# Mask and output biases loaded as single rows and spread by TensorE, first loads issued from two queues: a perceiver block on eight cores

## The chip, the cores and the metric

The kernel runs on the eight cores of one Trainium2 chip, each core on its own four of the 32 batches, with no exchange between them. The metric is the device time of the slowest core in microseconds (us).

## The reference, cut to what matters

Three residual layers act on `x` (32 batches, 32 rows, width 256):

```python
x = x + xattn(layernorm(x), ctx, ctx, mask, Wq, bq, Wk, bk, Wv, bv, Wo, bo)   # 257 keys a batch, 16 heads
x = x + attn(layernorm(x), Wq, Wk, Wv, Wo, bo2)                               # 32 rows, rotary, causal
x = x + ffn(layernorm(x), gate_w, w1, w2)                                      # 8 experts, capacity 8, hidden 1024
# in xattn: att = q k^T / sqrt(16); att = where(mask == 0, -inf, att); softmax; out @ Wo.T + bo
```

The mask is one row of 257 numbers for each batch, the same for every head and query. Each output bias is one row of 256.

## The kernel before, in words

Each engine runs one hand-written list of instructions, and semaphores order them: TensorE (`block.tensor`), ScalarE (`block.scalar`), GpSimd (`block.gpsimd`), VectorE (`block.vector`), and SyncE (`block.sync`), which issues every load in one queue. A core holds its 4 batches of 32 rows as 128 partitions, so the first two layers are done once and not in tiles; loops run over b (4 batches), c (two halves of the width) and, in the cross attention, over i = 0..15, where a step is one batch and four heads (`scores(i)` on TensorE, `maximum(i)` on VectorE, `exps(i)` on ScalarE). P is 128, KEYS 257, KP 258.

SyncE's list (L299 to L320) is: x, the first part of the constants (`cst`, 71 KB: column biases, identity, head mask), `wk` (256 KB), the context of batch 0 (`ctxT`, 258 KB), `wq`, `wv`, the mask of batch 0 (read 128 times, once for each partition, 129 KB), the context of batch 1, the rest of the constants (225 KB), the contexts of batches 2 and 3, the mask of the other three batches (again once for each partition, 387 KB), `late` (weights of the later layers, 1.3 MB), `bo_b` (both output biases, for each partition, 256 KB), and the expert weights `w1`, `w2` of 1 MB each.

The front of the kernel runs so. VectorE and GpSimd normalise x (L865 to L868, `deviation(0)`), TensorE turns it with the identity (L443) and does the first half of the key products of batch 0 (L448, `AHEAD`; operands are split in a high and a low part, so eight matmuls), then the query products (L453), the second half of the key products (L456), and `values(0)` (L459), which waits for `wvL` from GpSimd. ScalarE's list (L687 to L702) is: high part of `wk`, of context 0, copy of the turned x, high part of `wv`, `qtH` twice (query products plus bias), `keys(0, 0)`, context 1, `keys(0, 1)`, `values(0)`, context 2. VectorE's list (L863 to L939) is: the low parts of `wk` and context 0, `mask_terms` of batch 0 (the mask as 0 or the most negative number, in bf16), then for both c `qtL`, `query_block`, `keys`, `query_block`, then `maximum(0)`, `maximum(1)`, `mask_terms` of batches 1 to 3, the query blocks and keys of batch 1, and `maximum(2)`. `maximum` subtracts the mask term from the scores and takes the row's maximum. GpSimd (L814 to L824) does the low parts of `wv` and of contexts 1 to 3, and query blocks of batches 2 and 3; later it adds the output biases to the two residuals (L829 `xb`, L831 `x1b`), and `deviation(1)` ahead of the second layer, whose result VectorE's `diagonal` (L996) and TensorE's L528 wait for. The first output product is L508 (value bias times Wo) and L512.

Of the kernel before, what the change touches and what calls it, by code (L numbers as in the profile page):

```python
# [25 lines left out]
KP = KEYS + 1  # L26
# [63 lines left out]
F32_MAX = float(np.finfo(np.float32).max)  # L90
# [16 lines left out]
def perceiver(nc, a, out):  # L107
    with ExitStack() as ctx:
        def sb(name, shape, dt=F32):
            return ctx.enter_context(nc.sbuf_tensor(name, shape, dt))  # L110
# [61 lines left out]
        mask_i, mask_all = laid("mask_i", 0, [B, KP], I32), laid("mask_all", B * KP, [B, KP], BF16)  # L172
        kblk = laid("kblk", 0, [C, B, 8 * S])
# [10 lines left out]
        bo_b = sb("bo_b", [P, 2, D])  # L184
# [10 lines left out]
        xb, x1, x1b, xT2 = sb("xb", [P, D]), sb("x1", [P, D]), sb("x1b", [P, D]), sb("xT2", [P, C, P])  # L195
# [20 lines left out]
        d_mask = [sem(f"d_mask{n}") for n in range(2)]  # L216
# [5 lines left out]
        pool_i = sig("pool_i", ["eps", "power", "vz", "ones"])  # L222
        pool_w = sig("pool_w", ["wvL", "ctx1", "ctx2", "ctx3", "causal8", "bv"])
        pool_q = sig("pool_q", [f"{z}{b}{c}" for b in (2, 3) for z in "HL" for c in range(C)])
        pool_x = sig("pool_x", ["xbo", "x1b"])
        dve_i = sig("dve_i", ["zeros", "mask0", "mask1", "vlast", "xb"])
        dve_c = sig("dve_c", ["wkL", "ctx0"])
# [58 lines left out]

        value_bank = (obk, tb[1], kv[0], kv[1])
# [11 lines left out]
        def _(sp):  # L299
            sp.dma_start(x_sb[:], a["x"]).then_inc(d_x, 16)  # L300
            sp.dma_start(cst[:, 0:EARLY], a["consts"][:, 0:EARLY]).then_inc(d_early, 16)
            sp.dma_start(wk[:], a["wk"]).then_inc(d_wk, 16)

            def load_context(b):
                sp.dma_start(ctxT[:, :, b], a["ctx"][b]).then_inc(d_ctx[b], 16)  # L305

            load_context(0)
            sp.dma_start(wq[:], a["wq"]).then_inc(d_wq, 16)
            sp.dma_start(wv[:], a["wv"]).then_inc(d_wv, 16)

            sp.dma_start(mask_i[:, 0], a["mask"][0:KP].partition_broadcast(P)).then_inc(d_mask[0], 16)
            load_context(1)
            sp.dma_start(cst[:, EARLY:], a["consts"][:, EARLY:]).then_inc(d_cst, 16)
            for b in range(2, B):
                load_context(b)
            sp.dma_start(mask_i[:, 1:].rearrange("p b k -> p (b k)"), a["mask"][KP:].partition_broadcast(P)).then_inc(d_mask[1], 16)
            sp.dma_start(late[:], a["late"]).then_inc(d_late, 16)
            sp.dma_start(bo_b[:].rearrange("p j n -> p (j n)"), a["bo"].partition_broadcast(P)).then_inc(d_bo, 16)
# [21 lines left out]
        def _(pe):  # L340
# [117 lines left out]
            pe.wait_ge(*act_w("wvH"))  # L458
            values(0, low=pool_w("wvL"))  # L459
# [48 lines left out]
            product(sbk[2][:, 0:D], [(bv_rep[:, j], wo[:, j]) for j in range(C)]).then_inc(pe_c.sem, 1)  # L508
# [55 lines left out]
            for c in range(C):  # L564
                pe.wait_ge(*act_s(f"rep{c}"))
                mm(score[c][:, 0:P], ri_rep[:, c].rearrange("p h d -> p (h d)"), ident, start=True, stop=True
                   ).then_inc(pe_ss.sem, 1)
            for j in range(C):
                pe.wait_ge(*dve_s(f"att{j}"))
                m = mm(sbk[2][:, 0:D], att2[:, j].rearrange("p b q -> p (b q)"), wo2[:, j], start=(j == 0), stop=(j == C - 1))  # L570
# [84 lines left out]
        def _(act):  # L655
            A = act.activation

            def context(b):
                act.wait_ge(d_ctx[b], 16)
                A(ctxH[:, :, b], ctxT[:, :, b], ACT.Copy).then_inc(act_c.sem, 1)  # L660
# [30 lines left out]
            A(xT1[:, 1], tb[1][:, 0:P], ACT.Copy).then_inc(act_xT.sem, 1)  # L691
            act.wait_ge(d_wv, 16)
# [97 lines left out]
        def _(pool):  # L790
# [3 lines left out]
            pool.memset(vz[:], 0.0).then_inc(pool_i.sem, 1)  # L794
# [20 lines left out]
            deviation(0)  # L815
            pool.wait_ge(*act_w("wvH"))
# [24 lines left out]
        def _(dve):  # L841
# [32 lines left out]
            def mask_terms(n, b):  # L874

                dve.wait_ge(d_mask[n], 16)
                TS(mask_all[:, b], mask_i[:, b], 0.0, -F32_MAX, ALU.is_equal, ALU.mult).then_inc(dve_i.sem, 1)
# [39 lines left out]
            mask_terms(0, slice(0, 1))  # L917
# [10 lines left out]
            for p in range(9):  # L928
# [3 lines left out]
                if p == 0:  # L932
                    mask_terms(1, slice(1, B))
# [47 lines left out]
            dve.wait_ge(*pool_x("xbo"))  # L981
            TT(xb[:], sbk[2][:, 0:D], xb[:], ALU.add).then_inc(dve_i.sem, 1)
# [72 lines left out]
            dve.wait_ge(*pool_x("x1b"))  # L1055
            summed(x2[:], sbk[2][:, 0:D], x1b[:], 2).then_inc(dve_s.sem, 1)
# [115 lines left out]
```

## Time and profile before

| | |
|---|---|
| median of 2 runs | 89.21 us (88.79 to 89.62) |
| the profiled execution, its own time | 88.61 us |
| its span on the slowest core (core 2) | 86.8 us, the eight cores 84.4 to 86.8 |
| granted TensorE clock, core 2 | 0.961 of full speed |
| busy, core 2 | PE 71.7 us (83%), DVE 47.2, ACT 35.1, POOL 18.6 |
| DMA | 21.42 MB in 4985 packets, mean 247 GB/s |
| largest piece of the chain that ended last | DMA of `mask_i`, 11% |

The span runs from the first to the last instruction of a core; the time lies 1.8 us above it. PE is TensorE's matmuls, DVE VectorE, ACT ScalarE, POOL GpSimd, SPq SyncE's queue of DMA issues. A row of a timeline tells the start in us, the duration, the engine, the line of the kernel, the output and inputs, their shapes, how many were merged, and in brackets how long the engine had been idle and what ended that.

### The profile page before, as it was taken

The numbers are of one execution on the slowest core, as the hardware profiler recorded it, in microseconds if no ns is written. First come the engines' busy times: TensorE is split into PE (matmuls) and PEld (weight loads), VectorE is DVE, ScalarE is ACT, GpSimd is POOL, SyncE is SP. The second block draws the span as 40 slices with busy tenths as digits, with TensorE's granted clock in tenths as the row PEclk, the third lists the DMA queues.
The fourth block names the chain that finished last, engine by engine and source line by source line (L and its number), as shares of the span: only waits on it lengthen the run. The fifth ranks groups of instructions, "written<-read, shape, count | busy, mean of one in ns | idle before, by whom it ended". The sixth has DMA issues, their size and how long they took to land.

```text
span 86.8 us, 1910 instructions; the slowest of 8 cores (84.4 to 86.8 us)
## 1 busy us (share of the span) xinstructions
PE 71.7 (83%) x741; PEld 49.6 (57%) x744; DVE 47.2 (54%) x160; ACT 35.1 (40%) x91; POOL 18.6 (21%) x32
## 2 busy tenths in 40 slices
PE   4950999874879999999758839987899999999960
PEld 1300999774759999987547313652475225458520
DVE  1214248679886778278668999457584013005040
ACT  5023256680578479672010776431208225202000
POOL 6020323999970000000042630000200000000000
PEclk9999579999999999999999996599999999999999
DMA  1899899989999999999999999999999960000001
GB/s 32 109 240 218 68 217 358 245 281 263 307 370 355 359 370 306 343 389 362 298 332 317 332 328 332 351 328 336 317 355 374 336 260 11 0 0 0 8 0 60
DMA packets 4985, 21.42 MB, mean 247 GB/s; under 512 B 496, under 2 KB 2160, under 8 KB 2800
## 3 DMA queue, kind: packets, MB, share of 16 engines
q1 hardware_dynamic: 4976, 21.30, 78.5%
q8 instruction: 6, 0.10, 0.5%
q14 instruction: 3, 0.02, 0.1%
HBM read 21.16 MB, written 0.13 MB: 245 GB/s over the span
## 4 chain that ended last, share of the span: by engine, by line
PE 53%; DVE 18%; DMA 11%; SPq 8%; ACT 3%; issue 2%; POOL 1%; DVEq 0%
DMA mask_i<-in_mask 11%; PE kv L352 6%; PE sbk L352 6%; PE sbk L624 4%; PE kv L605 4%; SPq L305 4%; PE kv L624 4%; PE sbk L347 4%; PE tb L409 3%; PE obk L426 2%; PE sbk L605 2%; PE obk L605 2%; DVE rs L1017 2%; PE sbk L553 2%; DVE roped L1021 2%
## 5 line engine op out<-in xcount | busy, mean ns | idle before, releaser
L678 ACT ACTIVATE probs<-scored,nmax 128x257 f32<-128x257 f32 x16 | 8.0, 505 | 6.9 <-DVE nmax L895 6.8
L352 PE MATMUL kv<-ctxH,wkH 128*128 128x258 f32 x16 | 3.9, 330 | 4.4 <-ACT ctxH L660 2.7
L895 DVE CUSTOM_DVE_ANT_0 scored<-sbk,mask_all 128x257 f32<-128x257 f32 x16 | 6.2, 421 | 2.3 <-PE sbk L352 2.0
L810 POOL TENSOR_TENSOR var<-mv,eps 128x1 f32<-128x1 f32 x3 | 0.6, 189 | 31.2 <-DVE mv L849 31.2
L347 PE MATMUL obk<-zeros 128*128 128x512 bf16 x13 | 5.0, 551 | 1.2 <-DVE zeros L863 1.2
L352 PEld LDWEIGHTS kv<-ctxH,wkH 128*128 128x128 f32 x16 | 2.9, 222 | 4.8 <-issue 4.8
L409 PE MATMUL tb<-cst,probs 128*128 128x128 f32 x32 | 4.9, 274 | 0.4 <-ACT probs L678 0.4
L352 PE MATMUL sbk<-kH,qblkH 128*128 128x258 f32 x16 | 5.2, 322 | 0.0
L881 DVE SCALAR_TENSOR_TENSOR kL<-kv,cst,kH 128x258 fp32r<-128x258 f32 x8 | 3.6, 481 | 2.3 <-ACT kH L664 2.3
L799 POOL TENSOR_TENSOR ctxL<-ctxT,ctxH 128x516 fp32r<-128x516 f32 x3 | 4.1, 1377 | 3.1 <-ACT ctxH L660 3.0
L347 PE MATMUL sbk<-zeros 128*128 128x512 bf16 x14 | 4.6, 467 | 0.2 <-issue 0.2
L352 PE MATMUL sbk<-kL,qblkH 128*128 128x258 f32 x16 | 4.5, 283 | 0.0
L352 PE MATMUL sbk<-kH,qblkL 128*128 128x258 f32 x16 | 4.5, 282 | 0.0
L685 ACT ACTIVATE pT<-tb 128x512 f32<-128x512 f32 x6 | 3.5, 588 | 1.3 <-PE tb L409 1.3
L409 PEld LDWEIGHTS tb<-cst,probs 128*128 128x128 f32 x32 | 3.7, 143 | 0.6 <-issue 0.6
L728 ACT ACTIVATE kblk<-roped,cst 128x128 f32<-128x128 f32 x8 | 2.6, 390 | 3.6 <-DVE roped L1021 3.6
L347 PEld LDWEIGHTS obk<-zeros 128*128 128x128 bf16 x14 | 1.7, 127 | 3.6 <-issue 1.9
L352 PE MATMUL kv<-ctxH,wkL 128*128 128x258 f32 x16 | 3.7, 316 | 0.0
L624 PE MATMUL sbk<-w,hidT 128*32 128x256 f32 x64 | 3.7, 380 | 0.0
L605 PE MATMUL kv<-w,xin 128*32 128x512 f32 x32 | 3.6, 595 | 0.0
L624 PE MATMUL kv<-w,hidT 128*32 128x256 f32 x64 | 3.6, 379 | 0.0
L352 PE MATMUL kv<-ctxL,wkH 128*128 128x258 f32 x16 | 3.2, 294 | 0.4 <-POOL ctxL L799 0.4
(213 smaller groups left out, 174.5 us busy)
## 6 DMA issues: line engine op xcount, KB each, us to landing
w<-in_w SPq DMA_DIRECT2D x16, 1024.0 KB, 20.3
late<-in_late SPq DMA_DIRECT2D x1, 1288.0 KB, 12.3
ctxT<-in_ctx SPq DMA_DIRECT2D x4, 258.0 KB, 9.0
mask_i<-in_mask SPq DMA_DIRECT2D x1, 387.0 KB, 9.7
wk<-in_wk SPq DMA_DIRECT2D x1, 256.0 KB, 4.3
wq<-in_wq SPq DMA_DIRECT2D x1, 256.0 KB, 5.7
wv<-in_wv SPq DMA_DIRECT2D x1, 256.0 KB, 5.9
bo_b<-in_bo SPq DMA_DIRECT2D x1, 256.0 KB, 13.9
```

The costliest lines, as they stand in the source:

```text
L305: sp.dma_start(ctxT[:, :, b], a["ctx"][b]).then_inc(d_ctx[b], 16)
L347: mm(bank[:], zeros[:, 0:P], zeros[:], start=True, stop=True)
L352: m = mm(out, *terms[n], start=(n == 0), stop=(n == len(terms) - 1))
L409: m = pe.transpose(tb[p % 2][:, o:o + P], probs[:, p % 2, gg, kt * P:(kt + 1) * P], ident)
L605: m = mm(o[Q * j:Q * (j + 1), :], xin[:, c, e], w1[e][:, c, n * 512:(n + 1) * 512], start=(c == 0), stop=(c == C - 1))
L624: m = mm(y_bank[g][Q * j:Q * (j + 1), 0:D], hidT[g][:, k, Q * j:Q * (j + 1)], w2[e][:, k], start=(k == 0), stop=(k == HC - 1))
L678: A(probs[:, p % 2, i % 2, 0:KEYS], scored[:, i % RING], ACT.Exp, bias=nmax[:, i:i + 1], scale=-1.0, accum_out=rsum[:, b, g:g + 1]).then_i ...
L685: A(pT[:, p % 2].rearrange("p g k n -> p (g k n)"), tb[p % 2][:], ACT.Copy).then_inc(act_t.sem, 1)
L728: A(kblk[:, c].rearrange("p b (h k) -> p b h k", h=8)[:, :, h], roped[:, 0, c].rearrange("p (b k) -> p b k", b=B), ACT.Copy, scale=k_("hea ...
L799: TT(ctxL[:, :, b], ctxT[:, :, b], f32(ctxH[:, :, b]), ALU.subtract).then_inc(pool_w.sem, 1)
L881: STT(kL[:, c, b], kv[c][:, 0:KP], bk[:, c:c + 1], f32(kH[:, c, b]), ALU.add, ALU.subtract).then_inc(dve_k.sem, 1)
L895: dve.tensor_tensor_reduce(scored[:, i % RING], sbk[i % 3][:, 0:KEYS], mask_all[:, i // G, 0:KEYS], -1.0, 3e38, ALU.add, ALU.min, accum_ou ...
```

## The change

The masks of all four batches (1032 integers) and the two output biases (512 numbers) are loaded as one row each into one partition. GpSimd turns the mask row into a bf16 row. TensorE multiplies a row of ones (128 columns, one partition) with each batch's mask row into one PSUM bank, and ScalarE (batches 3 and 2) and VectorE (batches 0 and 1) copy the four banks to `mask_all`. The output biases become one more matmul in each output product; GpSimd's two additions go. Context 0, the first constants, the mask row and the bias row are issued from ScalarE's queue, ahead of ScalarE's work; the order of the rest on SyncE changes. GpSimd's clearing of `vz` moves from the start to after its query blocks.

```diff
+        mask_row = laid("mask_row", 3 * B * KP // 2 + 4, [B, KP], BF16)
-        bo_b = sb("bo_b", [P, 2, D])
+        bo_row = sb("bo_row", [1, 2, D])
+        ones_row = sb("ones_row", [1, P], BF16)
+        mask_bank = (*sbk, obk)
@@ sync
             sp.dma_start(x_sb[:], a["x"]).then_inc(d_x, 16)
-            sp.dma_start(cst[:, 0:EARLY], a["consts"][:, 0:EARLY]).then_inc(d_early, 16)
             sp.dma_start(wk[:], a["wk"]).then_inc(d_wk, 16)
-            load_context(0)
             sp.dma_start(wq[:], a["wq"]).then_inc(d_wq, 16)
             sp.dma_start(wv[:], a["wv"]).then_inc(d_wv, 16)
-            sp.dma_start(mask_i[:, 0], a["mask"][0:KP].partition_broadcast(P)).then_inc(d_mask[0], 16)
-            load_context(1)
+            for b in range(1, B):
+                sp.dma_start(ctxT[:, :, b], a["ctx"][b]).then_inc(d_ctx[b], 16)
             sp.dma_start(cst[:, EARLY:], a["consts"][:, EARLY:]).then_inc(d_cst, 16)
-            for b in range(2, B):
-                load_context(b)
-            sp.dma_start(mask_i[:, 1:].rearrange("p b k -> p (b k)"), a["mask"][KP:].partition_broadcast(P)).then_inc(d_mask[1], 16)
             sp.dma_start(late[:], a["late"]).then_inc(d_late, 16)
-            sp.dma_start(bo_b[:].rearrange("p j n -> p (j n)"), a["bo"].partition_broadcast(P)).then_inc(d_bo, 16)
@@ tensor
             for c in range(C):
                 product(kv[c][:, 0:KP], key_terms(0, c), AHEAD)
+            pe.wait_ge(*pool_i("mask"))
+            for b in range(B):
+                mm(mask_bank[b][:, 0:KP], ones_row[:], mask_row[0:1, b], start=True, stop=True).then_inc(pe_m.sem, 1)
...
             pe.wait_ge(*act_w("wvH"))
+            pe.wait_ge(*act_m("mask3"))
             values(0, low=pool_w("wvL"))
...
-            product(sbk[2][:, 0:D], [(bv_rep[:, j], wo[:, j]) for j in range(C)]).then_inc(pe_c.sem, 1)
+            pe.wait_ge(*pool_i("ones"))
+            pe.wait_ge(d_bo, 16)
+            product(sbk[2][:, 0:D], [(bv_rep[:, j], wo[:, j]) for j in range(C)] + [(ones[0:1], bo_row[0:1, 0])]
+                    ).then_inc(pe_c.sem, 1)
...
+            mm(sbk[2][:, 0:D], ones[0:1], bo_row[0:1, 1], start=True, stop=False)
@@ scalar
+            act.dma_start(ctxT[:, :, 0], a["ctx"][0]).then_inc(d_ctx[0], 16)
+            act.dma_start(cst[:, 0:EARLY], a["consts"][:, 0:EARLY]).then_inc(d_early, 16)
+            act.dma_start(mask_i[0:1].rearrange("p b k -> p (b k)"), a["mask"][None]).then_inc(d_mask, 16)
+            act.dma_start(bo_row[:].rearrange("p j n -> p (j n)"), a["bo"][None]).then_inc(d_bo, 16)
...
             A(xT1[:, 1], tb[1][:, 0:P], ACT.Copy).then_inc(act_xT.sem, 1)
+            for b in (3, 2):
+                act.wait_ge(*pe_m(f"mask{b}"))
+                A(mask_all[:, b], mask_bank[b][:, 0:KP], ACT.Copy).then_inc(act_m.sem, 1)
             act.wait_ge(d_wv, 16)
@@ gpsimd
-            pool.memset(vz[:], 0.0).then_inc(pool_i.sem, 1)
+            pool.memset(ones_row[:], 1.0).then_inc(pool_i.sem, 1)
...
             deviation(0)
+            pool.wait_ge(d_mask, 16)
+            pool.tensor_scalar(mask_row[0:1], mask_i[0:1], 0.0, -BF16_MAX, ALU.is_equal, ALU.mult).then_inc(pool_i.sem, 1)
...
-            pool.wait_ge(d_bo, 16)
-            TT(xb[:], x_sb[:], bo_b[:, 0], ALU.add).then_inc(pool_x.sem, 1)
+            pool.memset(vz[:], 0.0).then_inc(pool_i.sem, 1)
             deviation(1)
-            TT(x1b[:], x1[:], bo_b[:, 1], ALU.add).then_inc(pool_x.sem, 1)
@@ vector
-            mask_terms(0, slice(0, 1))
+            for b in range(2):
+                dve.wait_ge(*pe_m(f"mask{b}"))
+                dve.tensor_copy(mask_all[:, b], mask_bank[b][:, 0:KP]).then_inc(dve_i.sem, 1)
...
-                    mask_terms(1, slice(1, B))
...
-            dve.wait_ge(*pool_x("xbo"))
-            TT(xb[:], sbk[2][:, 0:D], xb[:], ALU.add).then_inc(dve_i.sem, 1)
+            TT(xb[:], sbk[2][:, 0:D], x_sb[:], ALU.add).then_inc(dve_i.sem, 1)
...
-            summed(x2[:], sbk[2][:, 0:D], x1b[:], 2).then_inc(dve_s.sem, 1)
+            summed(x2[:], sbk[2][:, 0:D], x1[:], 2).then_inc(dve_s.sem, 1)
```

## Rows read from the trace of the kernel before

**Rows 1.** The chain that ended last: start, duration, what; core 2.

```profile
8.06 9.72 DMA mask_i<-in_mask
...
17.81 0.90 DVE mask_all L877
...
42.05 0.88 PE obk L512 x4
...
45.45 0.75 DVE diagonal L996
```

**Rows 2.** Timeline of VectorE on core 2, 12 to 23 us.

```profile
12.08 0.35 DVE L921 SCALAR_TENSOR_TENSOR qtL<-tb,cst,qtH 128x128 f32<-128x128 f32 x1 [0.41 <-ACT qtH L697]
12.35 0.41 DVE L885 TENSOR_TENSOR qblkH<-qtH,cst 128x256 fp32r<-128x256 f32 x1
...
16.23 0.41 DVE L895 CUSTOM_DVE_ANT_0 scored<-sbk,mask_all 128x257 f32<-128x257 f32 x1
...
22.33 0.41 DVE L895 CUSTOM_DVE_ANT_0 scored<-sbk,mask_all 128x257 f32<-128x257 f32 x1
```

**Rows 3.** Timeline of ScalarE on core 2, 0 to 13 us.

```profile
0.74 1.28 ACT L688 ACT_TABLE_LOAD   x1 [0.74 <-PEq L1159]
5.95 0.63 ACT L688 ACTIVATE wkH<-wk 128x512 fp32r<-128x512 f32 x1 [3.93 <-DMA wk<-in_wk]
7.85 0.63 ACT L660 ACTIVATE ctxH<-ctxT 128x516 fp32r<-128x516 f32 x1 [1.27 <-DMA ctxT<-in_ctx]
...
9.37 0.63 ACT L693 ACTIVATE wvH<-wv 128x512 fp32r<-128x512 f32 x1 [0.73 <-DMA wv<-in_wv]
11.60 0.37 ACT L697 ACTIVATE qtH<-tb,cst 128x128 fp32r<-128x128 f32 x1 [1.60 <-PE tb L352]
...
12.47 0.47 ACT L664 ACTIVATE kH<-kv,cst 128x258 fp32r<-128x258 f32 x1
```

**Rows 4.** Timeline of TensorE on core 2.

```profile
5.48 0.41 PE L385 MATMUL tb<-cst,xn 128*128 128x128 f32 x2 [0.29 <-DVE xn L868]
8.58 0.77 PE L352 MATMUL kv<-ctxH,wkH 128*128 128x258 f32 x2 [2.69 <-ACT ctxH L660]
...
10.44 1.73 PE L352 MATMUL tb<-xT,wq 128*128 128x128 f32 x8
...
46.34 0.46 PE L528 MATMUL tb<-diagonal,ones 128*128 128x128 f32 x2 [0.37 <-DVE diagonal L996]
```

**Rows 5.** Timeline of TensorE on core 1, the same products.

```profile
7.64 0.48 PE L352 MATMUL kv<-ctxH,wkH 128*128 128x258 f32 x2 [1.69 <-ACT ctxH L660]
...
8.68 1.05 PE L352 MATMUL tb<-xT,wq 128*128 128x128 f32 x8
```

**Rows 6.** Timeline of VectorE on core 3, 11 to 22 us.

```profile
11.38 0.35 DVE L921 SCALAR_TENSOR_TENSOR qtL<-tb,cst,qtH 128x128 f32<-128x128 f32 x1 [1.68 <-ACT qtH L697]
...
13.45 1.26 DVE L885 TENSOR_TENSOR qblkH<-qtH,cst 128x256 fp32r<-128x256 f32 x1
...
16.98 0.86 DVE L877 TENSOR_SCALAR mask_all<-mask_i 128x774 bf16<-128x774 int32 x1
...
21.47 0.41 DVE L895 CUSTOM_DVE_ANT_0 scored<-sbk,mask_all 128x257 f32<-128x257 f32 x1
```

**Rows 7.** Timeline of SyncE's queue on core 2: DMA issues.

```profile
2.11 0.62 SPq L305 DMA_DIRECT2D ctxT<-in_ctx  x1
...
8.06 1.80 SPq L316 DMA_DIRECT2D mask_i<-in_mask  x1
```

**Rows 8.** Groups of GpSimd by form: count, busy, mean ns, idle before.

```profile
L799 POOL TENSOR_TENSOR ctxL<-ctxT,ctxH 128x516 fp32r<-128x516 f32 x3 | 4.1, 1377 | 3.1 <-ACT ctxH L660 3.0
...
L794 POOL MEMSET vz<- 128x1024 f32 x1 | 1.0, 952 | 0.0
...
L831 POOL TENSOR_TENSOR x1b<-x,bo_b 128x256 f32<-128x256 f32 x1 | 0.7, 722 | 0.0
L827 POOL COPY bv_rep<-cst 128x256 f32<-128x256 f32 x1 | 0.4, 397 | 0.0
```

More of the change, by code:

```diff
@@ L87, in __call__ @@
         return self.sem, self.at[step]
-F32_MAX = float(np.finfo(np.float32).max)
+BF16_MAX = float(np.uint32(0x7F7F0000).view(np.float32))
 VALUES_AT = {4: 2, 6: 3}
@@ L194, in perceiver @@
         att = sb("att", [P, C, P])
-        xb, x1, x1b, xT2 = sb("xb", [P, D]), sb("x1", [P, D]), sb("x1b", [P, D]), sb("xT2", [P, C, P])
+        xb, x1, xT2 = sb("xb", [P, D]), sb("x1", [P, D]), sb("xT2", [P, C, P])
         rc, swapped, rs = sb("rc", [P, 2, C, P]), sb("swapped", [P, 2, C, P]), sb("rs", [P, 2, C, P])
@@ L215, in perceiver @@
             sem(n) for n in ("d_x", "d_early", "d_cst", "d_wk", "d_wq", "d_wv", "d_late", "d_bo", "d_out"))
-        d_mask = [sem(f"d_mask{n}") for n in range(2)]
+        d_mask = sem("d_mask")
         d_ctx = [sem(f"d_ctx{b}") for b in range(B)]
@@ L221, in perceiver @@
         name = "{}{}".format
-        pool_i = sig("pool_i", ["eps", "power", "vz", "ones"])
+        pool_i = sig("pool_i", ["eps", "power", "row", "ones", "mask", "vz"])
         pool_w = sig("pool_w", ["wvL", "ctx1", "ctx2", "ctx3", "causal8", "bv"])
         pool_q = sig("pool_q", [f"{z}{b}{c}" for b in (2, 3) for z in "HL" for c in range(C)])
-        pool_x = sig("pool_x", ["xbo", "x1b"])
         dve_i = sig("dve_i", ["zeros", "mask0", "mask1", "vlast", "xb"])
+        act_m = sig("act_m", ["mask3", "mask2"])
+        pe_m = sig("pe_m", [f"mask{b}" for b in range(B)])
         dve_c = sig("dve_c", ["wkL", "ctx0"])
@@ L393, in scores @@
                     pe.wait_ge(*(dve_q if b < 2 else pool_q)(f"L{b}{g // 2}"))
+                if i < 2:
+                    pe.wait_ge(*dve_i(f"mask{i}"))
                 if i >= 3:
@@ L567, in _ @@
                    ).then_inc(pe_ss.sem, 1)
+            mm(sbk[2][:, 0:D], ones[0:1], bo_row[0:1, 1], start=True, stop=False)
             for j in range(C):
                 pe.wait_ge(*dve_s(f"att{j}"))
-                m = mm(sbk[2][:, 0:D], att2[:, j].rearrange("p b q -> p (b q)"), wo2[:, j], start=(j == 0), stop=(j == C - 1))
+                m = mm(sbk[2][:, 0:D], att2[:, j].rearrange("p b q -> p (b q)"), wo2[:, j], start=False, stop=(j == C - 1))
             m.then_inc(pe_ss.sem, 1)
@@ L873, in _ @@
             context(0)
-            def mask_terms(n, b):
-                dve.wait_ge(d_mask[n], 16)
-                TS(mask_all[:, b], mask_i[:, b], 0.0, -F32_MAX, ALU.is_equal, ALU.mult).then_inc(dve_i.sem, 1)
+            for b in range(2):
+                dve.wait_ge(*pe_m(f"mask{b}"))
+                dve.tensor_copy(mask_all[:, b], mask_bank[b][:, 0:KP]).then_inc(dve_i.sem, 1)
             def keys(b, c):
@@ L892, in maximum @@
                     dve.wait_ge(*dve_i(f"mask{i // G}"))
+                if i == 2 * G:
+                    dve.wait_ge(*act_m("mask2"))
                 if i >= RING:
@@ L1054, in _ @@
             dve.wait_ge(*pe_ss("projected"))
-            dve.wait_ge(*pool_x("x1b"))
-            summed(x2[:], sbk[2][:, 0:D], x1b[:], 2).then_inc(dve_s.sem, 1)
+            summed(x2[:], sbk[2][:, 0:D], x1[:], 2).then_inc(dve_s.sem, 1)
             dve.wait_ge(*dve_s("x2"))
```

2 lines of the change are left out of this document (removed).

## The prediction

> **What bounds the kernel now.** I read the list of cores first: the slowest, core 2, spans 86.8 us, and the profiled time is 88.61. Then the chain of waits, in order of time, since shares of busy time (PE 83%) say nothing of one stage. Its first long piece is no engine: the chain stands on the load of the mask of batches 1 to 3, issued at 8.06 and landed 9.72 later, and goes on through VectorE's conversion of it, 0.90 us [rows 1]. Third I read VectorE's timeline there. `maximum(1)` is issued at 16.23 and done near 16.65 [rows 2], the conversion starts at 17.81: 1.16 of wait and 0.90 of work, 2.06 us, in which VectorE does nothing else, while the query blocks and keys of batch 1 stand behind it. TensorE in turn waits for those keys. From there to the end TensorE is nearly full, so the rest of the program follows the moment at which `maximum(2)` starts, 22.33 on core 2 [rows 2]. I call this moment T3 and work out how it moves; what comes after it moves along, but for two edits further on.
>
> The front of VectorE's list is not bound by the mask of batch 0 on this core: `qtL` at 12.08 was released by ScalarE's `qtH` [rows 2], and that by TensorE's query products [rows 3]. These stand behind the first key products, released at 8.58 by context 0 [rows 4], for which ScalarE had waited until 7.85 [rows 3]. So T3 has three parts: when the first key products start (8.58), from there to `qtL` (3.50), and from `qtL` to T3 (10.25, 2.06 of it the mask).
>
> **The first loads.** ScalarE's queue issues context 0 first. On SyncE it was fourth, at 2.11, an issue takes 0.62 [rows 7], and x, the first constants and `wk` lay ahead of it. It can land up to 1.37 us earlier by the time of issue alone. Against that, both queues feed the same transfers: x, `wk` and context 0 are 642 KB together, where 713 KB had landed by 7.85. And the first constants (71 KB) now come behind context 0; TensorE's turning of x needs them, and stands ahead of the key products. It took 0.41 at 5.48 [rows 4] and now becomes late rather than early. Bounds for the start of the key products: 6.5 (the two us that lay between `wk` at 5.95 and context 0 at 7.85 [rows 3] gone) to 8.9 (context 0 unmoved, the turning 0.3 behind it). I take 7.5, nearer to the middle: 1.1 earlier. ScalarE's four issues end near 3 us at 0.62 each, its table load of 1.28 follows, 4.3 us, and `wk` landed at 5.95 [rows 3]: hidden, with 1.6 us to spare. At 1.80 each, the longest issue [rows 7], they would end at 7.9, the table load at 9.2, and `wkH` would be 3 us late.
>
> The Trainium skill speaks against this part: "DMA: Bandwidth & Descriptors", Issuing engines are not separate DMA queues, says that loads issued by several engines run on the same DMA engines and interleave, so that only the sequencer's issue time is saved. No run here shows the two queues yet; by that rule context 0 lands no earlier than the bytes allow, which is the third rival below.
>
> **The mask's new way.** The row is 4 KB. It is third in ScalarE's queue and I let it land with the first constants, near 7.1. GpSimd's conversion of 1032 numbers on one partition is in no row. Bounds: the clearing of 1024, 0.95 us, and twice the two-input operation on 516, 2.75; a copy of 256 takes 0.40, so 1.6 for 1032 [rows 8]. I take 1.5 (a copy has one input, as this has): the row is there at 8.6. TensorE reaches it after its eight key products, which take 1.86 at the half clock (8.58 to 10.44 [rows 4]) or 1.04 at the full one (7.64 to 8.68 on core 1 [rows 5]). Which clock is granted cannot be known; core 1, idle for 1.69 before, kept the full one, core 2, idle for 2.69, did not. I take the mean, 1.45: 8.95, so the row is just in time, 0.35 to spare. A mask matmul has as many columns (258) as a key product: 0.13 to 0.23 each by the same rows, and below these if one pass is cheaper; four cost 0.7 and stand on the path. They end at 9.65.
>
> Now ScalarE: masks 3 and 2 are copied ahead of `wvH` and `qtH`. A PSUM read of 258 columns takes 0.47, `wvH` 0.63 [rows 3]; neighbours overlap by nearly 0.1 (`qtL` at 12.08 for 0.35, the next at 12.35 [rows 2]), so 0.1 for the semaphore, 0.37 + 0.37 + 0.54: `qtH` starts at 11.05. TensorE's first four query products need 0.5 to 0.9 after 9.65 (eight in 1.05 to 1.73 [rows 4, 5]) and are hidden here; the path has changed from TensorE to ScalarE. `qtL` follows 0.48 later, as at 11.60 and 12.08 [rows 2, 3]: 11.53, that is 0.55 earlier than before. So of the 1.1 gained by the loads half is given back. VectorE's two mask copies, 0.8 together, lie in its wait for `qtH`; if that cover is gone they cost 0.8. `values(0)` now waits for `mask3` and, behind ScalarE's delay, for `wvL`; its results are needed only at the first `attend`, so I cost it at nothing; if it held up `scores(0)`, which follows in TensorE's list, the query blocks of VectorE until 16 would still cover some 2 us.
>
> From `qtL` to T3, without the mask's wait and work, core 2 took 10.25 - 2.06 = 8.2, core 3 took 21.47 - 11.38 - 0.86 = 9.2 [rows 6]. The difference is query blocks that last 1.26 [rows 6] and not 0.41 [rows 2] when GpSimd works beside them. With `wvH` delayed to just ahead of `qtH`, GpSimd's `wvL` now falls on the first query block, so I take 9.2, and keep 8.2 to 9.7. T3 comes to 11.53 + 9.2 = 20.73, against 22.33: 1.6 us earlier.
>
> The Trainium skill, "GPSIMD Engine Reference", Key points, says that GpSimd shares its SBUF interface with VectorE and contends with instructions that have two SBUF inputs. The trace agrees (0.41 against 1.26 for the same operation), and by that rule this is where a part of the gain is lost.
>
> **The biases.** One more fp32 matmul of 256 columns ahead of the first output product: L512 does four in 0.88 [rows 1], so 0.22, on the path. The same matmul in the second layer stands ahead of the wait for `att2`, where TensorE is idle: nothing, 0.2 if it is not. GpSimd's `x1b` goes, 0.72 us [rows 8], which ran beside VectorE's `diagonal`, 0.75 us [rows 1]. TensorE waited 0.37 for that [rows 4]; alone `diagonal` should take under 0.3, and then the second key product of that layer, done 0.37 before, is the later one: gain 0.37 (0 if the length has another reason). `xb` on GpSimd and the moved clearing of `vz` lie far from the path. The loads shrink by 0.77 MB of 21.4; no expert weight was waited for, so that gives nothing at the end.
>
> **The sum.** T3 -1.6, bias matmul +0.22, `diagonal` -0.37: -1.75 us. 88.61 - 1.75 = 86.86 by the profiled execution; the median of the runs lies 0.60 above it, 89.21, so 87.46, rounded to 87.5. That is 1.9% below. About 2% is what a measurement of this kernel can tell from no change.
>
> **Rivals.** (1) The clock stays full and the loads come early: key products at 6.5, 1.04 for them, 0.52 for the masks, if the mask row is as early; `qtH` at 9.5, T3 at 19.2: 3.1 earlier, in sum -3.3, 85.9 us. For it: core 1's clock; against it: the constants behind context 0, and GpSimd's conversion, which must end by 7.5. (2) Slower than before: the mask row is late. Nothing ahead of it hides the wait: TensorE's query products, ScalarE's `wvH` and `qtH` and with them everything stand behind it. It starts to cost from 8.95, gives the forecast's gain back at 10.7, and with a landing at 9 (as a small transfer among large ones, or after slow issues at 1.80) and a conversion of 2.75 it ends at 11.75, 2.8 late: 87.5 + 2.8 = 90.3 us. Against it: only 329 KB stand ahead of it in its queue. (3) Two queues win nothing at the start, as the skill's rule has it: key products at 8.58, 1.1 later than I take, and the mask's way costs what it costs, 87.5 + 1.1: 88.6 us. For it: the bytes ahead of context 0 hardly shrink. (4) The wait on the mask was a cover for another: the keys of batch 1 from ScalarE are as late. On core 3, where no mask wait was, they were not; that would leave 88.3.
>
> **How the numbers follow.** Forecast 0.47, rival 1 0.15, rival 2 0.13, rival 3 0.18, rival 4 0.07. The forecast's own range is 86.5 to 88.3. The whole range runs from rival 1, a little below, 85.7, to 89.4, which takes in rivals 3 and 4 and the milder part of rival 2. Faster by over 2% means under 87.4: nearly half and a little more of the forecast's spread, with rival 1 and the lower tail of rivals 3 and 4: 0.46. Slower by over 2%, over 91.0, only the far part of rival 2: 0.06. The rest, 0.48.
>
> **What would show it.** Right: `maximum(2)` near 20.7 on the slowest core and no mask wait after `maximum(1)`; the first key products near 7.5; four mask matmuls without a wait for GpSimd; `qtH` released by ScalarE's own queue, not by TensorE; the first query block of VectorE near 1.2 long; `diagonal` under 0.3. Wrong: context 0 landing at 7.8 as before (rival 3); TensorE idle for `mask_row` (rival 2); a longer stretch from T3 to the end than 64.5 us, which would mean that the removed stall was refilled later.

## The result and the profile after

The changed kernel takes 90.72 us (median of 11 runs, 90.3 to 91.23) where the kernel before, beside it, took 89.49 (10 runs, 88.7 to 91.43). The ratio is 1.0193, with a 95% interval of 1.0155 to 1.0231: 1.9% slower, where 1.9% faster was forecast. The profiled execution took 90.6 us; its cores span 86.7 to 88.6, and the slowest is core 3. Ratios and intervals here and below leave out the slower executions, in which the cores of one die were held back, while a median given without a ratio takes in all of them.

The first stage of TensorE on core 3 after the change (start, duration, what, and in brackets the idle time before and what ended it):

```profile
9.02 0.69 PE L378 MATMUL tb<-cst,xn 128*128 128x128 f32 x2 [4.13 <-DMA cst<-in_consts]
9.36 0.78 PE L345 MATMUL kv<-ctxH,wkH 128*128 128x258 f32 x2
...
12.45 0.82 PE L447 MATMUL sbk<-mask_row,ones_row 1*128 1x258 bf16 x3 [1.02 <-POOL mask_row L828]
13.07 0.42 PE L447 MATMUL obk<-mask_row,ones_row 1*128 1x258 bf16 x1
13.41 2.08 PE L345 MATMUL tb<-xT,wq 128*128 128x128 f32 x8
```

Two waits are to be seen that the kernel before did not have [rows 4, 5]. TensorE turns x at 9.02, released by the first constants, and then it waits for the mask's row. The row is GpSimd's:

```profile
8.67 3.72 POOL L828 TENSOR_SCALAR mask_row<-mask_i 1x1032 bf16<-1x1032 int32 x1 [3.81 <-DMA mask_i<-in_mask]
```

It landed at 8.67, and its conversion took 3.72 us, two and a half times what I gave it and 1.0 above my upper bound. ScalarE on the same core:

```profile
2.06 0.59 ACTq L663 DMA_DIRECT2D mask_i<-in_mask  x1
2.67 0.23 ACTq L664 DMA_DIRECT2D bo_row<-in_bo  x1
2.94 1.28 ACT L696 ACT_TABLE_LOAD   x1 [2.94 <-issue]
7.26 0.63 ACT L696 ACTIVATE wkH<-wk 128x512 fp32r<-128x512 f32 x1 [3.04 <-DMA wk<-in_wk]
7.80 0.62 ACT L668 ACTIVATE ctxH<-ctxT 128x516 fp32r<-128x516 f32 x1
...
13.52 0.39 ACT L702 ACTIVATE mask_all<-obk 128x258 bf16<-128x258 f32 x1 [3.50 <-PE obk L447]
13.80 0.38 ACT L702 ACTIVATE mask_all<-sbk 128x258 bf16<-128x258 f32 x1
14.07 0.63 ACT L704 ACTIVATE wvH<-wv 128x512 fp32r<-128x512 f32 x1
14.74 0.37 ACT L708 ACTIVATE qtH<-tb,cst 128x128 fp32r<-128x128 f32 x1
```

The issues and the table load are early and hidden, as forecast. But ScalarE stands idle for 3.50 us ahead of its mask copies, with `wvH` and `qtH` queued behind them. `qtH` is at 14.74, where core 2 before had 11.60 [rows 3]. VectorE follows:

```profile
12.88 0.76 DVE L887 CAST mask_all<-sbk 128x258 bf16<-128x258 f32 x2 [2.24 <-PE sbk L447]
15.22 0.35 DVE L932 SCALAR_TENSOR_TENSOR qtL<-tb,cst,qtH 128x128 f32<-128x128 f32 x1 [1.58 <-ACT qtH L708]
15.49 0.84 DVE L895 TENSOR_TENSOR qblkH<-qtH,cst 128x256 fp32r<-128x256 f32 x1
...
24.21 0.41 DVE L907 CUSTOM_DVE_ANT_0 scored<-sbk,mask_all 128x257 f32<-128x257 f32 x1
```

On this core the third maximum (T3) starts at 24.21, 2.74 later than on the same core before [rows 6]. Later the bias matmuls show (TensorE, then VectorE, core 3):

```profile
42.80 1.13 PE L345 MATMUL sbk<-late,bv_rep 128*128 128x256 f32 x4
43.86 0.69 PE L345 MATMUL sbk<-bo_row,ones 1*128 1x256 f32 x2
44.49 1.13 PE L514 MATMUL obk<-late,att 128*128 128x256 f32 x4
...
58.98 0.69 PE L570 MATMUL sbk<-bo_row,ones 1*128 1x256 f32 x2
59.60 1.13 PE L573 MATMUL sbk<-late,att 128*128 128x256 f32 x4
```

```profile
48.17 0.29 DVE L1005 TENSOR_SCALAR diagonal<-cst,rstd 128x128 f32<-128x128 f32 x1 [0.77 <-POOL rstd L823]
```

Each bias matmul appears as two records and holds TensorE from 43.86 to 44.49 = 0.63 us. `diagonal` fell from 0.75 [rows 1] to 0.29.

One core says little, since the loads land differently on each. The table has the mean over the eight cores of the start of each mark, read from the timelines (us); "row" is the duration of the mask's conversion, the last column the time from T3 to the end of the span.

```
kernel       x turned  key products  row   mask matmul  qtH    qtL    T3     T3 to end
before       5.20      8.04          -     -            10.69  11.68  21.72  63.94
after        7.62      8.34          3.83  11.23        13.52  14.01  22.99  64.48
row_zero     7.36      8.08          -     9.71         11.86  12.35  21.06  64.78
conv_dve     7.48      8.21          0.68  10.07        12.35  12.83  21.65  64.77
bias_old     7.57      8.32          3.83  11.32        13.61  14.09  23.06  64.58
cst_first    5.73      9.10          3.72  11.93        14.22  14.71  23.42  64.83
one_queue    5.34      8.13          3.87  10.85        13.14  13.62  22.38  64.69
masks_late   7.64      8.47          3.88  12.65        11.30  11.78  21.45  64.50
mask_only    5.26      8.18          3.83  10.86        13.15  13.63  22.44  63.80
bias_only    5.31      7.88          -     -            10.55  11.36  21.65  64.70
x1b_moved    5.31      7.76          -     -            10.49  11.30  21.84  65.06
comb2        5.41      8.09          0.68  11.92        10.74  11.23  21.15  63.99
comb2_warm   5.41      8.04          0.68  10.61        9.98   10.46  19.25  66.00
before_warm  5.39      7.84          -     -            9.91   10.91  21.10  63.84
```

By it the mean span grew by 87.47 - 85.66 = 1.81 us: 1.27 up to T3, the rest behind it. There the time from T3 to VectorE's sum after the first layer's output product grew from 20.71 to 21.45 (+0.74, the first bias matmul), from there to the second layer's score products it fell from 8.32 to 7.89 (-0.43, `diagonal`), and from there to the second layer's sum it grew from 7.03 to 7.29 (+0.26, the second bias matmul).

The last of these means hides a part. On cores 2 and 7 before and on core 6 after, the stretch ahead of that sum is 0.75 us longer than on the others; TensorE's matmuls of zeros in it take 2.3 to 2.6 us there and 1.47 on core 3, so it runs at the half clock. From `att2` (its last piece on VectorE) to the sum, every core before took 1.08 us, and seven of the eight after took 1.46. So the second bias matmul costs 0.38. TensorE before, core 3, shows why it was not free:

```profile
55.46 0.49 PE L566 MATMUL obk<-cst,ri_rep 128*128 128x128 f32 x2
55.97 1.28 PE L570 MATMUL sbk<-late,att 128*128 128x256 f32 x4
```

The first product on `att2` starts right behind the one on `ri_rep`, so TensorE had almost no idle time ahead of it; it waits inside the group, for the second half of `att2`, and only 0.25 of the 0.63 us fits in there.

### The profile page after: what moved, and what is told of

Its sections match the earlier page's. It is cut to its first block, busy times and chain, and to the rows that moved or that the text cites. A ratio compares the mean times of both kernels' runs of the same rounds, so it can differ in the third digit from the quotient of the medians.

```text
span 88.6 us, 1930 instructions; the slowest of 8 cores (86.7 to 88.6 us)
## 1 busy us (share of the span) xinstructions
PE 74.2 (84%) x752; PEld 51.5 (58%) x752; DVE 47.7 (54%) x160; ACT 35.8 (40%) x93; POOL 20.9 (24%) x32
## 4 chain that ended last, share of the span: by engine, by line
PE 59%; DVE 20%; DMA 7%; POOL 4%; ACT 4%; issue 1%; ACTq 1%; DVEq 0%
PE sbk L345 8%; DMA mask_i<-in_mask 7%; PE kv L345 7%; POOL mask_row L828 4%; PE sbk L627 4%; PE kv L608 4%; PE kv L627 4%; PE obk L345 3%; PE tb L404 3%; DVE qblkH L895 2%; PE tb L345 2%; PE obk L421 2%; PE obk L608 2%; PE sbk L608 2%; DVE qblkL L895 2%; DVE rs L1026 2%
## 5 line engine op out<-in xcount | busy, mean ns | idle before, releaser
L828 POOL TENSOR_SCALAR mask_row<-mask_i 1x1032 bf16<-1x1032 int32 x1 | 3.7, 3722 | 3.8 <-DMA mask_i<-in_mask 3.8
L340 PE MATMUL sbk<-zeros 128*128 128x512 bf16 x16 | 4.1, 380 | 0.5 <-DVE total L864 0.5
L895 DVE TENSOR_TENSOR qblkH<-qtH,cst 128x256 fp32r<-128x256 f32 x4 | 4.2, 1077 | 0.0
L378 PE MATMUL tb<-cst,xn 128*128 128x128 f32 x2 | 0.7, 448 | 4.1 <-DMA cst<-in_consts 4.1
```

The costliest lines, as they stand in the source:

```text
L340: mm(bank[:], zeros[:, 0:P], zeros[:], start=True, stop=True)
L828: pool.tensor_scalar(mask_row[0:1], mask_i[0:1], 0.0, -BF16_MAX, ALU.is_equal, ALU.mult).then_inc(pool_i.sem, 1)
L895: TT(dst[:, c, b].rearrange("p (h q) -> p h q", h=8), over(src[:, c, b * S:(b + 1) * S], 8, 1), over(k_("headmask"), S, 2), ALU.mult).then ...
```

## The experiments

My theory after the result: three parts cost time, the late mask row, the first loads from two queues, and the bias matmuls. The rival: the loss is one thing only, the row or the clock of TensorE, and the rest costs nothing.

**row_zero: no conversion.** GpSimd clears the row instead of converting it (so the mask is left out of the computation):

```diff
+            pool.memset(mask_row[0:1], 0.0).then_inc(pool_i.sem, 1)
-            pool.wait_ge(d_mask, 16)
-            pool.tensor_scalar(mask_row[0:1], mask_i[0:1], 0.0, -BF16_MAX, ALU.is_equal, ALU.mult)...
```

> The kernel after with the mask row cleared at the start in place of being converted from the loaded mask: the conversion of 3.7 us and the wait for the mask's load are left out, the matmuls and copies stay. Theory A (the late row holds TensorE ahead of the query products, and ScalarE's wvH and qtH behind it): the mask matmuls start right after the key products, near 10.0 and not 11.2 in the mean of the cores, maximum(2) comes about 1.2 us earlier or more, the time is about 89.5 us. Theory B (what costs is the constants landing behind context 0 and the half clock): the time stays at 90.4 to 90.9.

Measured: 89.68 us (4 runs), beside 91.02 for the kernel before on that chip, whose seven runs scatter from 90.66 to 91.72; T3 21.06, 1.93 earlier than after. The medians stand at 0.985, without an interval, so I go by the trace. The late row, its load and its conversion together, was the main loss: these 1.93 us are more than the 1.27 by which T3 was late. T3 now comes 0.66 earlier than in the kernel before, so the mask's new way wins something once its row is early; comb2 below bears that out.

**conv_dve: the same conversion on VectorE.**

```diff
-            pool.tensor_scalar(mask_row[0:1], mask_i[0:1], 0.0, -BF16_MAX, ALU.is_equal, ALU.mult)...
+            dve.wait_ge(d_mask, 16)
+            TS(mask_row[0:1], mask_i[0:1], 0.0, -BF16_MAX, ALU.is_equal, ALU.mult)...
```

> The kernel after with the same conversion on VectorE, behind its low part of context 0, where it waits anyway. If the length of 3.7 us is GpSimd's: about 1 us on VectorE, the row ready near 10.3 in the mean, the time 0.8 to 1.2 us below the kernel after, near 89.7. If any engine needs as long for 1032 numbers in one partition: no change or a little slower, 90.7 to 91.5.

Measured: 89.59 us (4 runs), T3 21.65. VectorE's timeline on core 3, and how little of it the conversion takes there:

```profile
9.89 0.68 DVE L886 TENSOR_SCALAR mask_row<-mask_i 1x1032 bf16<-1x1032 int32 x1
11.69 0.76 DVE L889 CAST mask_all<-sbk 128x258 bf16<-128x258 f32 x2 [1.12 <-PE sbk L449]
```

The same operation, 0.68 against 3.72 us. It pulled T3 1.34 forward.

**bias_old: the biases as before, the rest of the change kept** (`bo_b` loaded over all partitions, `xb` and `x1b` on GpSimd, no bias matmuls).

> The kernel after with the output biases as before: loaded for every partition and added by GpSimd. The traces say that the bias matmuls cost 0.74 and 0.36 us and that the freed diagonal gave 0.45 back: so 0.65 us faster than the kernel after, near 90.1. The rival, that the two biases are neutral and the whole loss is the mask's: 90.7.

Measured: 91.51 us (91.16 to 92.35), beside the same 91.02. T3 is where it was (23.06). On cores 4 and 5 the granted clock fell to 0.81 from about 70 us on and cost them 2.7 us, so the time says nothing on the biases. The trace does, ahead of that: from T3 to the second layer's sum the mean is 36.01 us, where it was 36.06 before and 36.63 after. So the bias matmuls, `diagonal` taken off, cost 0.6 us, near the 0.65 that I expected.

**masks_late: mask matmuls behind the query products, ScalarE's copies behind `qtH`.**

```diff
             for c in range(C):
                 product(kv[c][:, 0:KP], key_terms(0, c), REST).then_inc(pe_k.sem, 1)
+            pe.wait_ge(*pool_i("mask"))
+            for b in range(B):
+                mm(mask_bank[b][:, 0:KP], ones_row[:], mask_row[0:1, b], ...).then_inc(pe_m.sem, 1)
```

> The kernel after with the four mask matmuls behind the query products and the second half of the key products, and all four copies on ScalarE behind keys(0, 1). Theory A: qtH is no longer behind the mask; it starts near 11.5 and not 13.5 in the mean; wvL stays behind the conversion on GpSimd (near 11.1). maximum(2) 1.0 to 2.0 us earlier, the time 88.8 to 89.8 us. Theory B: qtH moves by less than 0.5 us and the time stays above 90.2.

Measured: 91.28 us, where 88.8 to 89.8 was expected. The mean of T3 fell by 1.54 to 21.45, but over the cores it runs from 19.7 to 24.4, and the slowest core makes the time. Core 2, the latest (TensorE):

```profile
9.77 0.77 PE L345 MATMUL kv<-ctxH,wkH 128*128 128x258 f32 x2 [1.66 <-DVE wkL L881]
...
14.33 0.82 PE L455 MATMUL sbk<-mask_row,ones_row 1*128 1x258 bf16 x3
```

Its key products wait for `wkL`, so for a `wk` that landed late, and run at the half clock (0.77 for the first pair). Here the question opened that the last runs answer: what makes the late cores late?

**after_again and cst_first.** The changed kernel once more, and the changed kernel with the first constants ahead of context 0 in ScalarE's queue:

> The kernel after unchanged, beside three variants of it on the same chip, since the kernel before took 91.0 us on the chip of the last runs and 89.5 on the first. All theories: 1.015 to 1.023 of the kernel before.

> The kernel after with the first constants ahead of context 0 in ScalarE's queue. Theory B (the constants are late because 258 KB now stand ahead of them in their queue, and TensorE's turning of x with them): the turning starts near 5.3 as in the kernel before, not 7.6, the key products move from 8.3 to about 7.8; the mask row still holds TensorE until about 11, so the time falls by 0 to 0.3 us against the kernel after. The rival, that two queues slow each other whatever the order: the turning stays above 7.

Measured: ratios 1.0184 (1.0108 to 1.0261) and 1.027 (1.0169 to 1.0372). The expectation for cst_first held for the turning alone: the key products went to 9.10, not to 7.8, and the time did not fall. The constants came earlier (x turned at 5.73, not 7.62), but context 0 came later (ScalarE, core 3):

```profile
0.75 0.41 ACTq L661 DMA_DIRECT2D cst<-in_consts  x1
1.19 0.61 ACTq L662 DMA_DIRECT2D ctxT<-in_ctx  x1
...
4.83 0.63 ACT L696 ACTIVATE wkH<-wk 128x512 fp32r<-128x512 f32 x1 [0.67 <-DMA wk<-in_wk]
8.42 0.64 ACT L668 ACTIVATE ctxH<-ctxT 128x516 fp32r<-128x516 f32 x1 [2.95 <-DMA ctxT<-in_ctx]
```

`wk` is there at 4.8 and context 0 at 8.4; with context 0 first in its queue they were 7.26 and 7.80 on this core. What one gains the other loses; the key products need both.

**one_queue: the changed kernel with all loads on SyncE**, in the order x, first constants, `wk`, context 0, mask row, `wq`, `wv`, the other contexts, the rest of the constants, bias row.

> The kernel after with all loads on SyncE's queue in the order of before: x, constants, wk, context 0, then the mask row, wq, wv and the rest. If two queues bring nothing: ScalarE's high part of context 0 starts at 7.0 to 7.5 as in both kernels, the constants are in time (turning near 5.2), the mask row lands near 7.5, the time is within 0.3 us of the kernel after or a little below. If the second queue did help: context 0 0.5 us or more later, and the time 0.5 us above the kernel after.

Measured: 1.0135 (1.0088 to 1.0182). Key products 8.13, mask row converted from 6.91 on (7.34 after), T3 22.38: 0.61 us better than with two queues by the trace; the intervals of the two ratios overlap. The mask matmuls still start within 0.2 us of the row's end on every core (10.85 on the mean, 11.23 after), so the gain comes by the earlier row and not by the earlier key products. The Trainium skill ("DMA: Bandwidth & Descriptors", Issuing engines are not separate DMA queues) says that such loads interleave on the same DMA engines. These runs agree: the high parts of `wk` and of context 0 start at 6.42 and 6.96 on the mean in the changed kernel, at 4.69 and 8.37 in cst_first, and at 5.87 and 7.38 here.

**comb1: two queues with the constants ahead of context 0, conversion on VectorE, masks late, biases as before.**

> Constants first in ScalarE's queue, conversion on VectorE, mask matmuls late, biases as before with x1b moved on GpSimd behind the key blocks. If the four causes named so far are the whole loss: against the kernel before, the mask's stall of 0.7 to 2 us gone and diagonal 0.4 us shorter, so a ratio of 0.965 to 0.98. If another cost of the change is left: 0.99 or above.

Measured: 1.0088 (1.0036 to 1.0141), where 0.965 to 0.98 was expected if no other cost was left. With the constants first, its context 0 came at 8.57 and T3 at 22.26, 1.1 us later than in comb2, which differs in the queue alone. That is what the second queue in this order costs even without GpSimd's conversion.

**comb2: as comb1, with one queue on SyncE in the old order.**

> One queue on SyncE in the order of before, the mask's conversion on VectorE (0.68 instead of 3.8 us), the four mask matmuls behind the query products and ScalarE's copies behind `qtH`, both biases as in the kernel before (their sum x1b behind the key blocks on GpSimd). My theory (the loss is the wait for the mask row plus the two bias matmuls, and the mask's wait of before was worth removing): third maximum near 21.0 on the mean of the cores against 21.7 before, nothing lost later; ratio to before 0.975 to 0.99. Rival (the removed mask wait was only a cover for the keys of batch 1, so that nothing is to be had): third maximum at 21.7 or later, ratio 0.995 to 1.01.

Measured: 0.9889 (0.9801 to 0.9977, with only two executions of comb2 in it), and in a second call of the same program, comb2_again:

> The same program as comb2, once more. If the 1.1% below the kernel before is real, the ratio is again 0.98 to 0.995; rival (scatter of that call, with 6 undisturbed runs at most): 0.995 to 1.005.

0.9841 (0.977 to 0.9912). T3 is 21.15 and 20.59 on the mean. So the mask's load and wait, which the chain of before stood on [rows 1], were worth removing; rival 4 falls.

**mask_only and bias_only, one part each.** mask_only has the mask's new way with GpSimd's conversion on one queue; its biases are entirely as in the kernel before, `x1b` in its old place (the expectation says behind the key blocks: there the text and the kernel differ, `diagonal` is 0.75). bias_only is the kernel before with the two bias matmuls and nothing else:

```diff
-            product(sbk[2][:, 0:D], [(bv_rep[:, j], wo[:, j]) for j in range(C)])...
+            product(sbk[2][:, 0:D], [(bv_rep[:, j], wo[:, j]) for j in range(C)] + [(ones[0:1], bo_row[0:1, 0])])...
...
+            mm(sbk[2][:, 0:D], ones[0:1], bo_row[0:1, 1], start=True, stop=False)
```

> Only the mask's new way, with GpSimd's conversion; one queue on SyncE, biases as before with x1b behind the key blocks. My theory (loss = late row + bias matmuls): third maximum at 22.4 as in one_queue, 0.65 later than before, x1b gives 0.4 back: ratio 1.000 to 1.008. Rival (the bias matmuls cost nothing net, all the loss comes from the mask's row): ratio 1.012 or more, as one_queue had.

> The kernel before with only the two biases as matmuls. My theory: first bias matmul +0.63 (two records on TensorE), second +0.36, `diagonal` -0.45: +0.5 us, ratio 1.004 to 1.009. Rival (my prediction's step: +0.22, 0, -0.37): ratio 0.997 to 1.000.

Measured: 1.0045 (0.9941 to 1.0149) and 1.0056 (0.9989 to 1.0122). Neither interval excludes 1. The profiles are sharper: mask_only has T3 at 22.44, 0.72 later than before, and the same time behind it (63.80); bias_only has T3 as before and 0.76 more behind it. With the 0.61 of the second queue these are 2.1 us; by the mean spans alone the three are 0.58, 0.69 and 0.39, 1.66 in sum. The 1.81 measured lies between. Three parts, each a loss of under 1%, and none of them shown by an interval of its time.

**x1b_moved: the kernel before with GpSimd's `x1b` behind the key blocks.**

> The kernel before with nothing changed but the place of `x1b` in GpSimd's list: behind the four key blocks of the second layer. `diagonal` alone should take 0.29 instead of 0.74 and TensorE's wait for it vanish: -0.4 us, ratio 0.993 to 0.997. Rival (the wait is then for another, for instance the key blocks of GpSimd or the second key product): ratio 0.999 to 1.001 with `diagonal` short all the same.

Measured: 1.0026 (0.9947 to 1.0104). `diagonal` did fall to 0.29, but the sum met another victim. VectorE before (core 5), then VectorE and GpSimd in x1b_moved (core 5):

```profile
50.46 0.27 DVE L1021 TENSOR_TENSOR roped<-rc,rs 128x128 f32<-128x128 f32 x1
```

```profile
49.61 0.60 DVE L1021 TENSOR_TENSOR roped<-rc,rs 128x128 f32<-128x128 f32 x1
```

```profile
49.28 0.77 POOL L837 TENSOR_TENSOR x1b<-x,bo_b 128x256 f32<-128x256 f32 x1
```

`roped` went from 0.27 to 0.60: on the mean the time from TensorE's product on `diagonal` to the score products grew from 4.93 to 5.26, and of 0.45 won 0.33 was given back.

**comb2_warm and before_warm: the clock.** A pair of records of a 256 or 258 column product lasts 0.40 to 0.48 at 2.4 GHz and 0.57 to 0.77 at 1.2 (the first of a row is longer). I counted such pairs at the half clock from 6 us to T3 on each core. In comb2 the three cores with T3 at 22.8 to 23.0 (1, 6 and 7) have 10 to 15 of them, the others none to four, with T3 at 18.6 to 20.7; in masks_late the two latest cores have 10 each. In the kernel before no core has more than four and the last starts at 12.5; in the changed one the last starts between 15.2 and 17.4 on every core. The wait for the row is not all of that: in row_zero, which has no such wait, the last starts between 9.3 and 15.7, and in x1b_moved, whose first stage is that of the kernel before, four cores have eight, up to 13.6. The column of the granted clock does not always show it. Core 6 of comb2, first a row of its timeline, then its stretch:

```profile
8.83 0.63 PE L351 MATMUL kv<-ctxH,wkL 128*128 128x258 f32 x2
```

```profile
10.00:12.00 2.00, 2.00 (x11) 2.00 (x11) 0.24 (x1) 0.37 (x1) 1.15 (x1) 1.00 1.09 338
```

The column says 1.00, but 11 matmuls in two microseconds are what other cores do at 0.50. I go by the durations. Seven more matmuls of zeros fill TensorE's gap between the turning of x and the key products:

```diff
             turn([t[:, 0:P] for t in tb], xn1)
+            warm(obk, 7)
```

> comb2 with seven more matmuls of zeros in the gap of TensorE between the turning of x and the first key products (2.4 us of idleness on the mean). Theory (the cores that end last are those on which the granted clock falls to half at the first key products, about 2 to 4 us from the key products to the third maximum): no core at half clock from 8 to 16 us, third maximum at 19 to 20 on all cores, ratio to comb2 0.97 to 0.985. Rival (the clock falls for another reason, or VectorE's query blocks set the third maximum anyway): the same spread of 18.6 to 23 over the cores, ratio to comb2 0.995 to 1.01.

> The kernel before with the same seven matmuls of zeros. Theory (there the mask of batches 1 to 3, landing at 17.8, sets the third maximum on most cores, not the clock): third maximum down by 0.5 or less on the mean, ratio 0.993 to 1.000. Rival (the clock sets it there too): ratio under 0.985.

Measured: comb2_warm 0.9715 (0.9638 to 0.9793), five runs from 88.21 to 88.55. That is 0.987 of comb2_again on the same chip, between the expectation of 0.97 to 0.985 and its rival of 0.995 to 1.01, and the two intervals against the kernel before overlap. before_warm gave no ratio. TensorE on core 7 of comb2_warm, and then the stretches of core 7 in comb2_again and in comb2_warm (busy time of each engine, then the granted clock, DMA share, GB/s):

```profile
5.87 2.00 PE L346 MATMUL obk<-zeros 128*128 128x512 bf16 x7
8.49 0.48 PE L351 MATMUL kv<-ctxH,wkH 128*128 128x258 f32 x2 [0.62 <-ACT ctxH L668]
```

```profile
10.00:12.00 2.00, 2.00 (x11) 1.70 (x10) 0.83 (x3) 1.39 (x4) 0.69 (x1) 0.50 1.18 339
12.00:14.00 2.00, 1.43 (x7) 0.91 (x6) 2.00 (x4) 1.93 (x6) 1.39 (x1) 0.50 0.97 304
14.00:16.00 2.00, 2.00 (x12) 2.00 (x11) 0.82 (x3) 0.00 (x0) 0.00 (x0) 0.50 0.93 283
```

```profile
10.00:12.00 2.00, 1.62 (x14) 1.16 (x12) 1.27 (x3) 1.81 (x6) 1.32 (x2) 1.00 1.13 376
12.00:14.00 2.00, 1.33 (x11) 1.36 (x12) 2.00 (x4) 1.35 (x5) 1.24 (x1) 1.00 1.02 331
14.00:16.00 2.00, 2.00 (x19) 2.00 (x19) 2.00 (x9) 1.63 (x5) 0.43 (x1) 1.00 0.98 255
```

TensorE was idle 2.02 us ahead of the key products in comb2_again and 0.62 here, and it stays at 2.4 GHz, where comb2_again's core 7 did 11 matmuls in two microseconds at 1.2. T3 now lies at 18.8 to 20.3 on all cores, mean 19.25, where comb2_again had 18.4 to 22.1. The latest, at 20.32, is core 3, the only one that still has pairs at the half clock, four of them. In comb2_again the three cores with six to ten pairs (4, 5 and 7) have T3 at 21.3 to 22.1, the others at 18.4 to 20.7. The mean span fell from 86.81 to 85.25, by as much as T3 and a little more. Against the profile of comb2, whose T3 was 21.15, 1.9 us were won up to T3 and 2.0 lost behind it; that loss is the third clock of the last section, which comb2_again had too. The same pair on another chip:

> The same program as comb2_warm on another chip. If the clock of the first stage is what held back the late cores, the third maximum is again at 19 to 20.5 on all cores and the ratio to the kernel before 0.965 to 0.98. The second half of its gain may again be taken by a granted clock of 0.81 in the last stage (66 us to the end), about 2.3 us on the cores that show it. Rival (the ratio of the first call was one chip's): 0.985 to 0.995.

> The same program as before_warm, for an interval. Its profile showed the third maximum at 21.1 on the mean, 0.6 earlier than in the kernel before. Theory (the mask's load holds most cores, so the clock is worth little alone): ratio 0.99 to 1.00. Rival (the clock alone is worth what comb2_warm won): 0.97 to 0.98.

Measured: comb2_warm2 88.0 us (median of 12, 85.52 to 88.47) beside 89.96 for the kernel before (23 runs), T3 19.04; no interval was to be had, the medians stand at 0.978. before_warm2 1.0137 (1.0074 to 1.02), T3 21.00: outside the expected 0.99 to 1.00, and slower. Its T3 is 0.7 us earlier than before, but its time from T3 to the end is 65.30 on the mean, not 63.94, with the granted clock at 0.81 on cores 4 to 7; why its time came out longer is not shown beyond that. So the clock alone won no time in the kernel before, where T3 stays near 21; with the mask's change it did.

## Why the prediction was wrong

The frame held: T3 sets the end. The T3 to end time was 64.48 against the 64.5 named as its limit, `maximum(2)` no longer waits for a mask, and the 0.54 that this stretch grew by on the mean (63.94 before) is the bias matmuls' less what `diagonal` gave back, and not a stall filled again. T3 itself was forecast 1.6 earlier and came 1.27 later on the mean of the cores. Step by step:

- **Start of the key products, 8.58 to 7.5: failed, but it hardly cost time by itself here.** The mean went from 8.04 to 8.34. Context 0 came earlier (ScalarE's `ctxH` at 6.96, not 7.31), but the constants behind it moved the turning of x to 7.62, and `wk` came later. I had the counter-argument in the text, that both queues feed the same transfers, and took a middle of my bounds against it. one_queue and cst_first show that it decides: rival 3's mechanism, true here and even 0.3 worse. Since TensorE stood waiting for the row all the same, this step reached T3 only through the row's landing, 0.43 later than from one queue.
- **The mask row, ready at 8.6: failed, and it is the step that turned the sign.** The landing was right on the mean (7.34 for 7.1, though 6.55 to 8.67 over the cores). The conversion was taken at 1.5 with an upper bound of 2.75 and is 3.72 to 4.20. I scaled it from a copy and a two-input operation [rows 8]; neither compares or converts from integers. The row was ready at 11.2, 0.5 past the 10.7 at which rival 2 gives the forecast's gain back. Rival 2 is what happened, at 0.13 of chance: by its own rule 87.5 + 2.2 = 89.7. The 1.1 us of rival 3 must not be added, though 90.8 would look right: late key products cost nothing while TensorE waits for the row. What is missing is the bias matmuls: from the forecast of 87.46, T3 adds 22.99 - 20.73 = 2.26, the first bias matmul 0.52 more than forecast, the second 0.38, `diagonal` takes 0.06 off: 90.56, beside 90.72 measured.
- **From the mask matmuls to `qtH`, 2.10: right** (13.52 - 11.23 = 2.29; core 3 14.74 - 12.45 = 2.29). **`qtL` 0.48 behind, right** (0.49). **`qtL` to T3, 9.2: right** (8.98; query block 0.84 where GpSimd's `wvL` ran, 1.26 for the second).
- **First bias matmul, 0.22: mis-sized,** 0.63 by its records, 0.74 by the span. I divided the 0.88 of four records by four [rows 1]; an fp32 matmul is two records, so that row held two products. **Second, nothing: failed,** 0.38. I took TensorE for idle ahead of `att2`; it is busy with the products on `ri_rep` until then, and only 0.25 of the 0.63 us lies in a wait.
- **`diagonal`, -0.37: right,** -0.43. x1b_moved adds that the sum of GpSimd must vanish, not move.
- **Table load, issues, VectorE's mask copies, `values(0)` at nothing: right.**
- **The clock, a mean of 1.45 for the first key products:** it left out that the half clock can go on behind them, here to between 15.2 and 17.4 us on all cores, and that the time is the slowest core's, not the mean's. How much of that the late row brings on stays open.

## What to carry to other kernels

A small conversion on a path wants the engine that is fast per element, whatever its load: one partition of 1032 numbers took 0.68 us on VectorE and 3.72 on GpSimd, and where no row shows an operation, the bound must reach beyond the nearest row of another kind. Before a load goes to a second queue, ask which two transfers the next product needs together: bringing one forward pushes the other back. And removing a wait pays by the slowest core: look at the spread of the mark over the cores, not at one of them or at the mean.

## What the runs showed of the hardware

The conversion of 1032 int32 to bf16 on one partition of GpSimd costs 3.7 us, 3.6 ns for each number, while clearing as many takes 0.95 (row_zero); whether the integer input, the comparison or the bf16 output makes it so was not tried.

A third clock: in comb2_warm TensorE's granted clock is 0.81 from about 66 us to the end on six cores, and full on cores 2 and 3. Core 2 and core 7, same stretch (columns as above):

```profile
66.00:84.00 18.00, 13.64 (x184) 7.47 (x176) 2.95 (x8) 2.35 (x4) 0.00 (x0) 1.00 0.16 56
```

```profile
66.00:84.00 18.00, 16.68 (x185) 8.62 (x184) 3.28 (x8) 2.75 (x5) 0.00 (x0) 0.82 0.14 54
```

Matmuls that keep TensorE busy for 13.64 us on the one take 16.68 on the other. Core 2 spans 82.6 us, core 7 85.8. On the second chip cores 2 to 5 had it and ended at 85.8 to 86.3, the others at 82.4 to 83.7; the one run of 85.52 us had no core below 0.97 on the mean of its span. The profiled executions of the kernel before, of the changed one and of comb2 went without it; those of bias_old, x1b_moved and before_warm2 had it on two to four cores, and comb2_again, from about 69 us on, had it on the same six cores as comb2_warm. It comes and goes between executions of one program: comb2 and comb2_again are the same, and from T3 to the end they took 63.99 and 66.23 us on the mean. So a win of the first stage can be hidden by it, and a single profile can't tell; what brings this clock on was not tried. The Trainium skill ("TensorE: Matmul & The Clock Gate", Seeing it yourself) tells of a limiter that takes a whole die to 13/16 of the clock, which is 0.81; the level agrees, but in the second run cores 4 and 5 had it while cores 6 and 7 of the same die did not.
